# Expert chunks begun among the last softmax products, router work spread, and the experts of three pairs summed on VectorE

**Profile.** The page is one execution under the profiler, slowest core; times in us unless marked ns, Lnnn a source line. Parts: engine busy times, 40 slices in busy tenths (PEclk is TensorE's granted clock), DMA queues, the critical chain, the costliest instruction groups (busy, mean ns, idle before and its releaser), DMA issues.

```text
span 264.4 us, 6593 instructions
## 1 busy us (share of the span) xinstructions
PE 230.4 (87%) x2456; PEld 159.7 (60%) x2465; DVE 183.4 (69%) x440; ACT 163.6 (62%) x293; POOL 142.8 (54%) x177
## 2 busy tenths in 40 slices
PE   8978779879998999997799877997689899999986
PEld 3645445367676786885576655773256465566665
DVE  4137458732378578677879898866887669986572
ACT  2478754849877597753255534565667966666660
POOL 6997001113366574373081723667977576678771
PEclk9999999979999999998589999999999999999999
DMA  2575100000000000000000000000000000000000
GB/s 45 147 179 136 33 4 1 2 0 0 2 1 2 0 0 4 2 1 0 2 0 2 0 2 1 2 2 0 0 4 2 2 2 20 2 12 11 4 24 20
DMA packets 7467, 4.48 MB, mean 17 GB/s; under 512 B 6500, under 2 KB 6796, under 8 KB 7436
## 3 DMA queue, kind: packets, MB, share of 16 engines
q1 hardware_dynamic: 7436, 4.06, 6.5%
HBM read 3.53 MB, written 0.52 MB: 15 GB/s over the span
## 4 chain that ended last, share of the span: by engine, by line
PE 22%; DVE 21%; issue 5%; ACT 3%; POOL 2%; POOLq 0%; DVEq 0%; ACTq 0%
PE bank L1241 20%; DVE nmx L1027 3%; DVE shared L1204 3%; ACT shared L714 1%; DVE oT L1054 1%; POOL shared L406 1%; PE bank L1459 1%; ACT qT L727 1%; DVE ex L1035 1%; DVE rec L1053 1%; DVE nmT L1044 1%; DVE bank L1178 1%; DVE nmr L1036 1%; DVE bank L1098 1%; DVE bank L1097 1%
## 5 line engine op out<-in xcount | busy, mean ns | idle before, releaser
L1241 PE MATMUL bank<-early 64*64 64x256 f32 (+4 forms) x561 | 60.4, 356 | 10.7 <-DVE early L774 2.7
L406 POOL TENSOR_TENSOR shared<-shared 128x512 f16<-128x512 f32 x44 | 51.0, 1160 | 18.3 <-ACT shared L714 17.0
L1241 PEld LDWEIGHTS bank<-early 64*64 64x64 f32 (+3 forms) x561 | 32.3, 128 | 30.2 <-issue 7.1
L1204 DVE SCALAR_TENSOR_TENSOR shared<-bank,qT 128x512 f32<-128x512 f32 x44 | 30.1, 688 | 13.7 <-ACT qT L727 12.3
L344 POOL TENSOR_TENSOR stat<-stat,neghalf 128x4 f32<-128x4 f32 x16 | 16.2, 1013 | 42.6 <-DVE stat L859 29.3
L1241 PE MATMUL bank<-qT,shared 128*128 128x256 f32 x112 | 31.8, 396 | 3.8 <-DVE shared L885 3.0
L727 ACT ACTIVATE qT<-bank 128x512 f32<-128x512 f32 x44 | 26.3, 597 | 13.6 <-PE bank L1241 13.6
L714 ACT CAST shared<-shared 128x512 f16<-128x512 f32 x44 | 27.0, 615 | 7.8 <-DVE shared L1204 7.3
L439 POOL TENSOR_TENSOR oTx<-oT,oTx 128x512 f16<-128x512 f32 x16 | 19.1, 1191 | 19.5 <-ACT oTx L617 19.5
L1241 PE MATMUL bank<-onehot,w3h 128*128 128x512 f16 x88 | 26.3, 380 | 3.7 <-DVE shared L1204 3.4
L1241 PE MATMUL bank<-onehot,w1h 128*128 128x512 f16 x88 | 26.2, 379 | 0.0
(11 more groups left out here) (225 smaller groups left out, 483.2 us busy)
## 6 DMA issues: line engine op xcount, KB each, us to landing
early<-in_tcn_w_dram SPq DMA_DIRECT2D x2, 320.0 KB, 4.3
w1s<-in_w1m_dram SPq DMA_DIRECT2D x2, 256.0 KB, 3.6
qT<-in_w3m_dram SPq DMA_DIRECT2D x2, 256.0 KB, 3.5
out_dram<-L SPq DMA_DIRECT2D x8, 64.0 KB, 1.7
qw<-in_attn_q_dram SPq DMA_DIRECT2D x2, 128.0 KB, 2.9
hTs<-in_w2m_dram SPq DMA_DIRECT2D x1, 256.0 KB
cos<-in_cos_t_dram SPq DMA_DIRECT2D x2, 96.0 KB, 2.3
sin<-in_sin_t_dram SPq DMA_DIRECT2D x2, 96.0 KB, 2.1
```

The source lines that it names most:

```text
L406: nc.gpsimd.tensor_tensor(hhx[:, i, 1, :], hh[:, u % RING, :], hhx[:, i, 0, :], ALU.subtract).then_inc(S["lo_ready"], 1)
L1204: V_.scalar_tensor_tensor(hh[:, u % RING, :], bank[2 + u % 2][:, :], HH_SCALE / FFN_SCALE, sil[:, u % 2, :], ALU.mult, ALU.mult).then_inc( ...
L1241: return nc.tensor.matmul(out_, l_, r_, start=a, stop=z, skip_group_check=skip)
```

**Timings so far.**

- time, median of 3 runs: 265.33 us (265.09 to 265.8)
- the profiled execution: time, span: 266.08 us, 264.4 us
- granted TensorE clock over the span: 0.974 of full
- TensorE busy: 230.4 us, 87%
- VectorE busy: 183.4 us, 69%
- ScalarE busy: 163.6 us, 62%
- GpSimd busy: 142.8 us, 54%
- chain that ended last, by engine: PE 22%, DVE 21%, issue 5%, ACT 3%, POOL 2%

**Task.**

```python
x = x + y @ wo.T                       # y: causal softmax attention, 4 heads of 16
flat = _rmsnorm(x, ln2_w).reshape(-1, Cx)
probs = jax.nn.softmax(flat @ router_w.T, axis=-1)
tp, ti = jax.lax.top_k(probs, TOPK)    # TOPK = 2 of NE = 8
tp = tp / (jnp.sum(tp, axis=-1, keepdims=True) + 1e-09)
weights = jnp.sum(tp[..., None] * jax.nn.one_hot(ti, NE, dtype=flat.dtype), axis=1)
out = jnp.zeros_like(flat)
for e in range(NE):
    hh = jax.nn.silu(flat @ w1[e].T) * (flat @ w3[e].T)      # 170 hidden channels
    out = out + weights[:, e:e + 1] * (hh @ w2[e].T)
return x + out.reshape(Bx, Tx, Cx)
```

**Modification.** The matmuls of chunks 0, 1 and 2 are placed before and between the last two sequences' values and output rows, and the loop over sequences is one pass shorter on each engine. For this the banks of the chunks are renamed: w1 goes to banks 0 and 4, w3 to 3 and 5, w2 to 6 and 1, and bank 2, in which the output rows land, serves the router of pairs 2 and 3 and the sum later. The last sequence's shares, head sum and normalisation, and the router steps of pairs 2 and 3, are placed behind chunks 1 to 14. For the pairs 0 to 2 VectorE sums the experts (`weigh_add`, `add_first`, `add_halves`) instead of the identity matmuls; the last pair keeps `last_sum`. The copy of the second pair's transposed rows moves from ScalarE to VectorE.

```diff
--- before.py
+++ after.py
@@ -194,8 +194,9 @@
         RMS_SQUARE, RMS_ROWS = {4: 0, 5: 1, 7: 2}, {5: 0, 6: 1, 8: 2}
-        GATE_STEPS = ((1, 2, 3), (8, 9, 13), (19, 20, 22), (24, 25, 27))
-        ROUTE_BANK = ((1, 0), (1, 0), (6, 256), (6, 288))
+        GATE_STEPS = ((4, 5, 6), (13, 14, 16), (21, 22, 24), (25, 26, 27))
+        ROUTE_BANK = ((1, 0), (1, 0), (2, 256), (2, 288))
+        A_BANK, B_BANK, DOWN_BANK, SUM_BANK = (0, 4), (3, 5), (6, 1), 2
         geP = bank[7][:, 0:256].rearrange("p (a i j) -> p a i j", a=4, j=NE)
         lP = bank[7][:, 256:288].rearrange("p (a e) -> p a e", a=4)
         sumP, recP = bank[7][:, 288:292], bank[7][:, 292:296]
@@ -461,23 +462,31 @@
                         variance_root(p + 2)
             low_rows(TILES - 1)
             pair_parts(2)
-            for b in range(1, B + 1):
+            for b in range(1, B):
                 if b == 1:
                     variance2_root(3)
                     square2_root(3)
                 if b in RMS_ROWS:
                     third_split(RMS_ROWS[b])
-                if b in RMS_SQUARE:
+                if b in RMS_SQUARE and b < B - 1:
                     third_root(RMS_SQUARE[b])
                 head_sum(b - 1)
                 if b % 2 == 0:
                     both_rows(b // 2 - 1)
             for u in range(PAIRS * CH):
                 low_part(u)
-                if u == 1:
-                    third_root(PAIRS - 1)
+                if u == 2:
+                    third_root(2)
+                if u == 3:
+                    third_split(2)
                 if u == 4:
-                    third_split(PAIRS - 1)
+                    head_sum(B - 1)
+                if u == 6:
+                    third_root(3)
+                if u == 8:
+                    third_split(3)
+                if u == 12:
+                    both_rows(3)
...
@@ -688,24 +697,27 @@
                     .then_inc(S["rexp_ready"], 1)
             h_rows(2)
-            for b in range(B + 1):
+            for b in range(B - 1):
                 if b >= 1:
                     y_rows(b - 1)
                 if b == 3:
                     h_rows(3)
                 if (b, 0) in STACK_B:
                     stacked(STACK_B[b, 0])
-                if b in (6, 7):
-                    f_rows(b - 6, 1)
-                if b in (7, 8):
-                    router_exp(b - 7)
+                if b == 6:
+                    f_rows(0, 1)
                 for u in range(3):
                     if u == 2 and (b, 1) in STACK_B:
                         stacked(STACK_B[b, 1])
-                    if b < B:
-                        probs(b, u)
+                    probs(b, u)
                 if (b, 2) in STACK_B:
                     stacked(STACK_B[b, 2])
+            probs(B - 1, 0)
+            y_rows(B - 2)
+            probs(B - 1, 1)
+            probs(B - 1, 2)
+            router_exp(0)
+            router_exp(1)
             def high_part(u):
                 n_, i = u // CH, u % CH
                 act.wait_ge(S["hh_ready"], u + 1)
@@ -714,17 +726,19 @@
                 nc.scalar.copy(hhx[:, i, 0, :], hh[:, u % RING, :]).then_inc(S["hi_ready"], 1)
             for u in range(PAIRS * CH):
-                if u == 4:
-                    f_rows(2, 6)
-                if u == 11:
-                    f_rows(3, 6)
-                if u == 14:
+                if u == 1:
+                    y_rows(B - 1)
+                if u == 7:
+                    f_rows(2, SUM_BANK)
+                if u == 13:
+                    f_rows(3, SUM_BANK)
+                if u == 20:
                     router_exp(2)
                     router_exp(3)
                 act.wait_ge(S["a_ps"], u + 1)
                 if u >= 2:
                     act.wait_ge(S["hh_ready"], u - 1)
-                nc.scalar.activation(sil[:, u % 2, :], bank[u % 2][:, :], ACT.Silu,
+                nc.scalar.activation(sil[:, u % 2, :], bank[A_BANK[u % 2]][:, :], ACT.Silu,
                                      scale=1.0 / FFN_SCALE).then_inc(S["sil_ready"], 1)
                 if u:
                     high_part(u - 1)
@@ -1074,6 +1088,11 @@
             def b8(ap):
                 return ap.unsqueeze(2).to_broadcast([P, 4, NE])
+            def router_rows(p, b_):
+                dve.wait_ge(S["trf_ps"], p + 1)
+                V_.tensor_copy(fTs[:, 4 * p:4 * p + 4, :].rearrange("p a b -> p (a b)"),
+                               bank[b_][:, 0:256].bitcast(f16)).then_inc(S["fTs_ready"], 1)
             def router_in(p):
...
@@ -1119,7 +1138,7 @@
             row_max(0)
             exact_parts(1)
             max_out(0)
-            for b in range(B + 1):
+            for b in range(B):
                 if b + 1 < B:
                     row_max(b + 1)
                 if b == 0:
@@ -1132,12 +1151,15 @@
                     exact_parts_end(3)
                 if b in RMS_ROWS:
                     rms_rows(RMS_ROWS[b])
-                if b in (7, 8):
-                    router_in(b - 7)
+                if b == 7:
+                    router_rows(1, 1)
+                    router_in(1)
                 if b >= 1:
                     share(2 * b - 2)
                 if b + 1 < B:
                     max_out(b + 1)
+                if b == 6:
+                    router_in(0)
                 if b == 1:
                     ln2_b(3)
...
@@ -1165,35 +1187,53 @@
                 return bank[b_][:, :].rearrange("p (t e c) -> p t e c", t=4, e=2)[:, tt, :, :]
             def mix(n_, k, b_, tt=slice(0, 4)):
-                if n_:
-                    dve.wait_ge(S["sum_ps"], 2 * (n_ - 1) + k // 2 + 1)
                 dve.wait_ge(S["w2_ps"], 16 * n_ + 4 * k + tt.stop)
                 V_.tensor_tensor(moe[:, k, tt, :, :], downs(b_, tt), weights_of(n_, k, tt), ALU.mult) \
                     .then_inc(S["mix_ready"], 1)
             def mix_add(n_, k):
+                tt, b_ = slice(0, 4), DOWN_BANK[1]
+                dve.wait_ge(S["w2_ps"], 16 * n_ + 4 * k + 4)
+                link(V_.tensor_tensor(downs(b_, tt), downs(b_, tt), weights_of(n_, k, tt), ALU.mult))
+                dve.wait_ge(S["mix_ready"], 2 * n_ + k // 2 + 1)
+                V_.tensor_tensor(moe[:, k - 1, :, :, :], downs(b_, tt), moe[:, k - 1, :, :, :], ALU.add) \
+                    .then_inc(S["added"], 1)
+            def weigh_add(n_):
                 tt = slice(0, 4)
-                dve.wait_ge(S["w2_ps"], 16 * n_ + 4 * k + 4)
-                link(V_.tensor_tensor(downs(5, tt), downs(5, tt), weights_of(n_, k, tt), ALU.mult))
-                dve.wait_ge(S["mix_ready"], 2 * n_ + k // 2 + 1)
-                V_.tensor_tensor(moe[:, k - 1, :, :, :], downs(5, tt), moe[:, k - 1, :, :, :], ALU.add) \
+                dve.wait_ge(S["w2_ps"], 16 * n_ + 16)
+                link(V_.tensor_tensor(downs(DOWN_BANK[1], tt), downs(DOWN_BANK[1], tt), weights_of(n_, 3, tt), ALU.mult))
+                dve.wait_ge(S["mix_ready"], 2 * n_ + 2)
+                link(V_.tensor_tensor(downs(DOWN_BANK[1], tt), downs(DOWN_BANK[1], tt), moe[:, 2, :, :, :], ALU.add))
+            def add_first(n_):
+                dve.wait_ge(S["added"], 2 * n_ + 1)
+                link(V_.tensor_tensor(downs(DOWN_BANK[1], slice(0, 4)), downs(DOWN_BANK[1], slice(0, 4)), moe[:, 0, :, :, :], ALU.add))
+            def add_halves(n_):
+                V_.tensor_reduce(bank[SUM_BANK][:, 0:256].rearrange("p (t c) -> p t c", c=C),
+                                 bank[DOWN_BANK[1]][:, :].rearrange("p (t e c) -> p t c e", t=4, e=2), AX, ALU.add) \
                     .then_inc(S["added"], 1)
             def result(n_):
                 g4 = slice(4 * n_, 4 * n_ + 4)
                 dve.wait_ge(S["hx_ready"], PAIRS)
-                dve.wait_ge(S["sum_ps"], 2 * n_ + 2)
-                V_.tensor_tensor(fin[:, g4, :], bank[6][:, 0:256].rearrange("p (t c) -> p t c", c=C), hx[:, g4, :],
-                                 ALU.add).then_inc(S["fin_ready"], 2)
+                dve.wait_ge(S["added"], 2 * n_ + 2)
+                V_.tensor_tensor(fin[:, g4, :], bank[SUM_BANK][:, 0:256].rearrange("p (t c) -> p t c", c=C),
+                                 hx[:, g4, :], ALU.add).then_inc(S["fin_ready"], 2)
             def last_result(i):
                 g2 = slice(TILES - 4 + 2 * i, TILES - 2 + 2 * i)
-                dve.wait_ge(S["sum_ps"], 2 * PAIRS - 1 + i)
-                V_.tensor_tensor(fin[:, g2, :], bank[(6, 0)[i]][:, 0:128].rearrange("p (t c) -> p t c", c=C),
-                                 hx[:, g2, :], ALU.add).then_inc(S["fin_ready"], 1)
+                dve.wait_ge(S["sum_ps"], 1 + i)
+                V_.tensor_tensor(fin[:, g2, :], bank[(SUM_BANK, A_BANK[0])[i]][:, 0:128]
+                                 .rearrange("p (t c) -> p t c", c=C), hx[:, g2, :], ALU.add) \
+                    .then_inc(S["fin_ready"], 1)
             for u in range(PAIRS * CH):
                 n_, i = u // CH, u % CH
@@ -1201,25 +1241,32 @@
```

(128 more changed lines are left out.)

**Outcome.** The kernel now needs 0.79% more time.

| | before | after |
|---|---|---|
| time, median of 7 runs each | 265.77 us (263.97 to 266.18) | 267.02 us (266.39 to 268.33) |
| profiled execution: time, span | 266.08, 264.4 us | 268.12, 266.3 us |
| TensorE, VectorE busy | 230.4, 183.4 us | 228.0, 188.8 us |
| granted clock over the span | 0.974 | 0.962 |

The kernel became slower: the ratio after to before is 1.0079, with a 95% interval of 1.0047 to 1.0112. The forecast was 6 us less.

A forecast was written before the change was run, and what follows sets the result against it. It took short dependent steps to bound the kernel until 184 us and a nearly full TensorE from 200 us. Gains of 2.8 and 5.0 less 1.7 made about 6 us, from 265.3 to 259.2 us, range 255.5 to 263.0.

The forecast's parts named there:

- 1.7 us given back by VectorE: Middle pairs: part of the freed TensorE time turns into waits for VectorE's chunk products, roughly 1.7 us.
- The step on the early start: TensorE, 180 to 190 us and just behind: chunks 0 to 2 start about 6 us earlier, filling 2.5 to 3 us idle.
- The term of the sums: TensorE's near-full stretches: six identity-sum calls leave, 6.7 us busy, 5 us counted; VectorE gets 4.2 us over three pairs.
- the way to a slower kernel: Chunk products delayed on in-order VectorE: TensorE stalls 0.3 us over some 30 chunks, 9 us lost, about 268 us; slower 0.09.

**Why the prediction was wrong.**

The prediction said 259.2 us, from 265.3: 2.8 us from chunks that start earlier, 5.0 us from identity sums that leave TensorE, and 1.7 us given back by VectorE. The kernel after took 267.02 us against 265.77 before, ratio 1.0079 (1.0047 to 1.0112).

In what follows, product n is VectorE's product for chunk n, one for each of the 44 chunks, and the time from one product to another measures the progress of the expert stage.

**The main cause.** The largest loss that is shown alone is the later ranking: the change puts VectorE's ranking and gates of pairs 2 and 3 one to two chunks later, into the stretch in which VectorE is already full. With only this moved in the kernel before, it took 267.07 us, ratio 1.0080 (1.0034 to 1.0126), as much as the whole change, and products 20 to 28 took 16.72 us instead of 14.15, against 1.31 us won before product 20. With the ranking of pairs 1 to 3 and the exponentials of pairs 2 and 3 put back in the kernel after, it took 266.16 us, ratio 1.0041 (1.0012 to 1.0071), and the same products 15.01 us instead of 17.06, in part because the clock did not fall there. In a kernel with early chunks and the sums on TensorE, the later places of the ranking and the exponentials made the difference between 266.61 us, ratio 1.0033 (1.0000 to 1.0065), and 268.72 us, ratio 1.0140 (1.0090 to 1.0190).

Second, the early chunks bring nothing where 2.8 us were counted. That same kernel of 266.61 us has, of the change, the early chunks on their renamed banks, the later normalisation and router steps of the last pairs, the later ranking of pair 0 and the moved copy; these were not taken apart. With the sums moved alone the kernel was at best a little faster: 264.26 us, 0.9974 (0.9939 to 1.0010).

The three parts measured alone, +0.80, +0.33 and -0.26%, sum to +0.87%, and the whole change measured +0.79%. That they agree is luck in part, since the parts do not simply add: the later ranking costs 0.80% in the kernel before, and, with pair 1's and the exponentials moved too, about 1.1% beside the early chunks and about 0.4% beside the early chunks and the sums on VectorE.

**A part of the loss is the clock.** The mean granted clock of a run goes with its time. Of the 53 runs of the kernel before made beside the experiments, the 14 at full clock had a median of 263.9 us, the 18 at 0.993 or 0.994 of 265.0, and the 10 at 0.986 or 0.987 of 266.0. None of the seven runs of the kernel after was above 0.987; the three there took 266.4 to 266.5 us. So at like clock the kernel after is slower by about 0.5 us, and the rest of the 1.25 us between the medians goes with a clock that fell more often. This compares runs of different hours, and a mean does not say where the clock fell, so the split is rough; no run holds the clock fixed. For the later ranking alone it does not matter: at 0.994 that kernel took 266.3 to 267.1 us where the one before took 265.0 to 265.7.

**The step on the early start failed.** The prediction took TensorE's idle time between 180 and 190 us as room that earlier chunks would fill for good. Counted from the last row maximum, the first chunk's first matmul came 4.7 us earlier instead of the forecast 6, and product 0 came 3.49 us earlier, but product 13 only 0.76 us. The waits mostly changed places. Who waited for whom, in the kernel before from 176 to 206.1 us (its product 13), total, times, longest:

```profile
PE bank L1241 <- DVE shared L1204: 2.3, 3, 1.0
PE bank L1241 <- POOL shared L406: 1.3, 1, 1.3
PE bank L1241 <- DVE oT L1054: 1.1, 2, 0.8
PE bank L1241 <- ACT yT L678: 0.5, 1, 0.5
```

and in the kernel after, from 176 to 205 us (its product 13):

```profile
PE bank L1612 <- POOL shl L340: 2.0, 1, 2.0
PE bank L1288 <- POOL shared L407: 1.8, 2, 1.5
PE bank L1288 <- DVE oT L1068: 0.6, 2, 0.3
```

These are 5.2 us before and 4.4 us after. The waits for chunk products (2.3 us) fell away, those for the last shares shrank from 1.1 to 0.6 us, and a wait of TensorE's transposes for GpSimd, 2.0 us, came in their place. Behind that wait TensorE's clock fell: of the next four pairs of 512-column matmuls one took 0.69 us until the next start and three took about 0.85, instead of 0.43. That is 1.5 us, more than the idle time saved. VectorE, too, waited just ahead of this, for GpSimd's root, because the last sequences' normalisation now stands in the same queues as the chunks. Timeline of VectorE, kernel after:

```profile
188.13 1.37 DVE L1085 TENSOR_TENSOR s<-idx,stat 128x256 f32<-128x256 f32 x1 [1.21 <-POOL stat L345]
```

Placing these steps one to three chunks later did not bring the time down: the kernel took 267.62 us, ratio 1.0081 (1.0048 to 1.0114). What products 0 to 5 won (7.57 us instead of 10.15), products 5 to 10 mostly lost (9.95 instead of 7.75). By product 28 its trace had won 1.7 us, and it lost 1.8 us behind it, where its clock fell to 0.67 between 235 and 240 us and that of the kernel after did not.

**The term of the sums was mis-sized.** Six calls freed about 5 us of TensorE, and 1.7 us was to come back. Alone in the kernel before, the move gained about 0.7 us by the ratio, not 3.3 (0.9974, 0.9939 to 1.0010, so no gain is not excluded). In that kernel products 13 to 20 were 0.67 us shorter and products 20 to 28 were 0.87 us longer; only behind product 28, where TensorE is the full engine, did the gain stay. Put back on TensorE in the kernel after, the sums made it 268.72 us. So it was not this part that made the change slower.

**A step was missing.** The sum of the prediction had no term for the new places of the ranking, although the profile before had VectorE busy 9.48 us of the ten between 220 and 230, and between 200 and 220 only 14.69 us of 20. Pair 2's ranking stood at the end of the roomy stretch, from 218.06 to 221.2 us, and moved behind product 21 into the full one. Pair 1's moved too, from 197.4 to 201.0 us in the kernel before to 205.6 to 209.1 in the kernel after, and the exponentials of pairs 2 and 3 moved from before chunk 14 to before chunk 20. After the change VectorE was busy 9.21 and 9.52 us of ten between 220 and 240. TensorE waited there 1.97, 0.98 and 1.61 us for products. The first of these comes with the later ranking: with only the sums put back it is still 1.97 us, and with the ranking put back 0.65 us. The wait of 1.61 us goes with the sums on VectorE: with the sums alone moved in the kernel before it is 1.61 us too, with only the sums put back in the kernel after 0.87, and with both ranking and sums put back none is there. Ahead of this, VectorE waited 2.73 us for ScalarE's Silu of chunk 20, which came behind the exponentials; what that cost was not taken apart from the ranking.

**What was right in it.** The prediction named the way to a slower kernel: VectorE runs in order, work between chunk products delays them, and about 268 us would result. It gave this 9 chances in 100, and had it as a stall of 0.3 us at each of some 30 chunks. That TensorE has two banks of each kind and then stalls is what the trace shows, as a few waits of 1 to 2 us, not 0.3 us at every chunk. The Trainium skill, "TensorE: Matmul & The Clock Gate", section "Architectural detail: the array is 16× 32×32, not 1× 128×128", says that ACT and DVE are strict FIFO. The trace agrees: between products 21 and 22 VectorE ran mix_add and four ranking steps, 2.9 us in all, while TensorE stood still for 1.97 us until product 22 was done.

**What stays open.** With only pair 1's ranking put back in the kernel after it took 269.91 us (four runs, 267.24 to 269.96), ratio 1.0139 (1.0082 to 1.0195), although putting back that of all pairs helped. Its products 0 to 13 took 0.93 us longer and 13 to 28 0.89 us less than in the kernel after, so nothing was won up to there; product 28 to the end took 30.97 us instead of 29.30, and there its granted clock was 0.82 and 0.84 (235 to 240 and 240 to 245 us) against 1.00. Why the clock fell there in this trace and not in that of the kernel after, behind the same wait of 1.61 us, no run shows. With the later placement and the sums on TensorE together it took 267.68 us, and I have no account of that number beyond the same stretches. What the early chunks' 0.33% consists of, clock, renamed banks or moved normalisation, was not separated.

**What to carry to other kernels.**

Idle time at the head of a stage is only worth something if the engine that paces the rest of the stage gets its work earlier too: follow the pacing engine's one instruction per tile from stretch to stretch, in both directions, before counting a filled gap as won. When small work is moved in an in-order queue, ask for each stretch how full that engine is; here moving it out of a stretch with room, one to two chunks later, cost 0.8%, and moving it by one chunk inside the full stretch changed nothing. Work moved from a full engine to another pays only in the stretches where the other has room. And where the times of one kernel spread with its granted clock, compare runs of like clock as well as the medians.

**What the runs showed of the hardware.**

The clock that TensorE is granted fell behind a wait of about 2 us (2.05 us at 190.83 in the kernel after, granted clock 0.83 between 190 and 200), and between 200 and 210 it was 1.00 again. It did not fall every time: in the kernel with pair 2's ranking one chunk earlier, TensorE waited as long at the same place and the clock stayed:

```profile
191.18 0.40 PE L1612 MATMUL bank<-ident,shl 128*128 128x128 f16 x4 [2.04 <-POOL shl L340]
```

Behind a wait of 1.61 us near 237 us it was the other way round: the clock stayed at 1.00 in the kernel after, and fell to 0.67 between 235 and 240 in the one with the later normalisation. The times spread with this: the kernel after took 266.4 to 266.5 us in the three runs with a mean granted clock of 0.987, 267.0 and 268.1 us in the two with 0.981, and 268.1 and 268.3 us in the two with 0.962.

ScalarE's change between Silu and the exponential and back, in its timeline after:

```profile
216.36 1.28 ACT L696 ACT_TABLE_LOAD   x1
217.65 0.35 ACT L696 ACTIVATE lg<-lg 128x32 f32<-128x32 f32 x2
218.02 1.28 ACT L741 ACT_TABLE_LOAD   x1
219.31 0.60 ACT L741 ACTIVATE qT<-bank 128x512 f32<-128x512 f32 x1
```

The two loads and the small exponentials between them take 2.95 us in which no Silu is made. The Trainium skill, "ScalarE: Activation LUTs", section "What ACT_TABLE_LOAD costs", has 1283 ns for the load, which the trace's 1.28 us agrees with, and a drain of about 1380 ns on top. Here the first load begins 0.02 us behind the cast before it, and the next instruction begins 0.01 us behind each load, so the measurement decides: no drain of that length is seen.
